# The order of GpSimd's work in a slot: root, copies, weight splits, then the four scatters of one chunk

**Profile.** How to read it: one execution, slowest core, us unless ns; L and a number is a source line. 1 busy time by engine, 2 the same in 40 slices (tenths; PEclk the granted TensorE clock), 3 DMA queues, 4 the chain that set the end, 5 groups by cost and what they waited for, 6 DMA issues and landing times.

```text
span 804.1 us, 18252 instructions
## 1 busy us (share of the span) xinstructions
PE 639.3 (80%) x4964; PEld 487.0 (61%) x4964; DVE 556.1 (69%) x1813; ACT 535.4 (67%) x1060; POOL 493.4 (61%) x892
## 2 busy tenths in 40 slices
PE   1687888888888988897889925699999999999400
PEld 0455666666666656565656624588888888888300
DVE  4567778768777777787786635477777777777346
ACT  3366867667766776786676815588888888888200
POOL 8343476656657575767576867077777677687700
PEclk9999999989999999999998966899999999999855
DMA  4766777658558676766575317787878777775078
GB/s 136 211 192 192 217 220 209 181 176 242 173 174 236 183 201 206 223 196 172 176 222 146 94 56 232 239 272 245 251 239 259 239 237 245 238 249 162 4 273 353
DMA packets 118905, 164.24 MB, mean 204 GB/s; under 512 B 22479, under 2 KB 77286, under 8 KB 118823
## 3 DMA queue, kind: packets, MB, share of 16 engines
q1 hardware_dynamic: 88711, 126.14, 51.1%
q10 hardware_dynamic: 21024, 20.06, 8.7%
q0 software_dynamic: 9088, 17.07, 6.7%
HBM read 73.07 MB, written 33.92 MB: 133 GB/s over the span
## 4 chain that ended last, share of the span: by engine, by line
PE 50%; issue 10%; DMA 9%; ACT 9%; ACTq 9%; POOL 6%; SPq 3%; DVE 3%; POOLq 0%; DVEq 0%
ACTq L1069 8%; PE bank L1261 4%; PE bank L1427 4%; PE bank L1412 4%; PE bank L1429 4%; PE bank L1415 4%; PE bank L1413 4%; PE bank L1428 4%; DMA qb<-negm 3%; DMA qb<-yd 3%; PE bank L1189 3%; PE bank L1276 3%; ACT pt L997 3%; PE bank L1249 3%; POOL xd L538 2%
## 5 line engine op out<-in xcount | busy, mean ns | idle before, releaser
L638 POOL DMA_INDIRECT yd<-vs,idt x156 | 165.0, 1058 | 86.3 <-DVE vs L949 47.9
L538 POOL DMA_INDIRECT xd<-rows,posi x128 | 128.8, 1006 | 109.7 <-DVE posi L800 79.9
L695 DVE TENSOR_REDUCE mx<-bank 128x4 f32<-128x480 f32 x256 | 159.7, 648 | 26.2 <-PE bank L1249 24.9
L997 ACT ACTIVATE pt<-bank,mcol 120x512 f32<-120x512 f32 x256 | 168.2, 690 | 11.5 <-PE bank L1261 11.3
L935 DVE TENSOR_TENSOR qb<-hid,qb 128x512 fp32r<-128x512 f32 x156 | 109.6, 703 | 72.2 <-ACT hid L1143 71.1
L1140 ACT ACTIVATE qb<-bank,btile 128x512 fp32r<-128x512 f32 x156 | 107.6, 690 | 37.1 <-PE bank L1429 29.3
L1261 PE MATMUL bank<-qb,dense 128*120 128x512 f32 x256 | 101.7, 467 | 15.5 <-DMA qb<-negm 9.9
L1143 ACT ACTIVATE hid<-bank,btile 128x512 f32<-128x512 f32 x156 | 106.3, 681 | 0.0
L1029 ACT ACTIVATE ots<-bank 128x512 f32<-128x512 f32 x64 | 38.2, 597 | 93.4 <-issue 45.7
L1249 PE MATMUL bank<-kb,dense 128*128 128x480 f32 x256 | 89.2, 431 | 4.9 <-DVE mx L695 2.6
L1276 PE MATMUL bank<-pt,vs 120*32 120x128 f32 x2048 | 70.8, 280 | 0.0
(11 more groups left out here) (169 smaller groups left out, 1547.3 us busy)
## 6 DMA issues: line engine op xcount, KB each, us to landing
kb<-wd SPq DMA_DIRECT2D x40, 512.0 KB, 5.4
qb<-wd SPq DMA_DIRECT2D x38, 512.0 KB, 5.2
qb<-dense SPq DMA_DIRECT2D x128, 128.0 KB
dense<-comp SPq DMA_DIRECT2D x64, 248.0 KB
kb<-dense ACTq DMA_DIRECT2D x128, 120.0 KB, 3.8
rows<-xd SPq DMA_DIRECT2D x39, 264.0 KB, 2.8
wd<-wsp SPq DMA_DIRECT2D x16, 512.0 KB
qb<-yd SPq DMA_DIRECT2D x16, 512.0 KB, 6.0
```

The costliest lines, as they stand in the source:

```text
L538: g.indirect_dma_start(xd, bass.IndirectOffsetOnAxis(ap=posi[r % 4][:, bk:bk + 1], axis=0), rows[r % 4][:, bk // 2, bk % 2, :], None, boun ...
L638: g.indirect_dma_start(yd, bass.IndirectOffsetOnAxis(ap=idt[k][:, j:j + 1], axis=0), yrow[p.parity][:, j, :], None, bounds_check=2 * NTOK ...
L695: v.tensor_reduce(mx[c % 2][:, :, gg, b], wide[m % 2][:, 0:J * KL].rearrange("p (j k) -> p j k", j=J), op=ALU.max, axis=AX.X).then_inc(w_f ...
L997: a.activation(pt[i % NP][:].rearrange("p j q -> p (j q)"), scores[t % 2][0:KL, :], ACT.Exp, bias=mcol[:, 2 * c + t // G:2 * c + t // G + ...
```

**Starting point.**

| | before |
|---|---|
| median of 3 runs | 805.78 us |
| profiled execution | 805.87 us, span 804.1 us |
| mean granted clock | 0.92 |
| busy: TensorE, VectorE, ScalarE, GpSimd | 639.3, 556.1, 535.4, 493.4 us |
| scatters to the experts' regions (L538) | 128, 128.8 us busy, 109.7 us idle before |
| scatters of results (L638) | 156, 165.0 us busy, 86.3 us idle before |

**Task.**

```python
# x: 64 x 128 tokens of 128 values; ctx: 64 x 120 x 128
x = x + attention(layernorm(x), ctx)         # 16 heads of 8, then @ Wo + bo
h = layernorm(x)
probs = softmax(h @ Wr.T)                    # 8 experts
topv, topi = top_k(probs, 2)
for e in range(8):                           # 128 -> 512 -> 128
    y_e = gelu(h @ W1[e] + b1[e]) @ W2[e] + b2[e]
x = x + sum_e(combine_e * y_e)               # combine: topv where e was chosen
```

**Modification.** Up to slot 32, a chunk's scatters were issued as two at the end of slot n (chunk n-4), one at the start of the next slot, and one behind the bias. Now all four of chunk n-5 stand at the end of slot n; the root stands first in the slot, then the copies, the bias and the weight splits. From slot 32 on the four scatters of chunk n-4 follow at a slot's end, as before.

```diff
-            def scatter(r, parts):
-
-                if 0 in parts:
-                    pool.wait_ge(pos_done, r + 1)
-                for bk in parts:
+            def scatter(r):
+
+                pool.wait_ge(pos_done, r + 1)
+                for bk in range(4):
...
-                late = chunk(n - 5) and n <= NCH
-                if late:
-                    scatter(n - 5, (2,))
+                if n <= NCH + 1:
+                    root(n)
+                if n == -3:
+                    pads(2)
+                    pads(3)
+                    set_up()
                 if chunk(n - 3):
                     copy_rows(n - 3)
                 if chunk(n):
                     if n == 0:
                         pool.wait_ge(bo_done, 2)
                     add_bias(n)
-                if late:
-                    scatter(n - 5, (3,))
-                if n <= NCH + 1:
-                    root(n)
-                if n == -3:
-                    pads(2)
-                    pads(3)
-                    set_up()
                 if n in WUNITS:
                     split_weights(WUNITS[n])
-                if chunk(n - 4):
-                    scatter(n - 4, (0, 1) if n < NCH else range(4))
+                if chunk(n - 5) and n <= NCH:
+                    scatter(n - 5)
+                if chunk(n - 4) and n >= NCH:
+                    scatter(n - 4)
```

**Estimate beforehand.** GpSimd was taken to be no bound in mid-stage, where nothing was expected, but to hold up TensorE's rows at the end of the stage; that term alone, +3 to +5 us, led to 809.5 us, range 799 to 820.

**Outcome.** Slower: a run takes 0.93% more time than it did.

The kernel after takes 812.53 us against 804.08 us (medians of 26 runs each); the ratio is 1.0093, with an interval of 1.0069 to 1.0117, so the change costs 7.5 us (0.93% of 804.08). Single executions of one kernel spread over some 13 to 16 us here. Every ratio leaves out the executions that lie more than 1.5% above the fastest of their kernel while the medians keep them, so that a ratio is not that of the two medians beside it (here these are 8.45 us apart), and in experiments F and G, where 7 of 23 executions of the kernel before are left out so and none of the changed kernel, the ratios come out on the large side.

A forecast was written before the change was run, and what follows sets the result against it.

The forecast's parts named there:

- In mid-stage I expect nothing: Attention slots: GpSimd loses 79.9 us of waiting for positions, but no other engine waited for them, so no effect.
- All inside their slack: Mid-stage slots: root a few us earlier, copies, bias and splits a little later, at no cost.
- The lag: End of stage: GpSimd one chunk further behind, by 6.1 us; chunk 30's last scatter ends near 500, about 5 us later.
- +3 to +5 us: End of stage: loads, eight tail writes and fourth tile's rows move by 5 us, less what the first tiles cover.
- The slower way that was named: Scatters start near the maxima copies' issue; 0.4 us lost in each of 28 slots gives 820 us; over 1% slower: 0.30.
- The faster way: Attention slots: scatters move away from key-block copies, shortening them by tenths of a us per slot: 797 us; over 1% faster: 0.15.

The follow-up runs named there:

- F: The whole change, but with the lag of one chunk made up in slot 28 instead of 32, against the kernel before: 809.0 against 806.27 us, ratio 1.0052.
- G: The kernel before with 3.2 us of GpSimd idling in each of slots 8 to 27, against the kernel before: 808.07 against 806.27 us, ratio 1.007.

**Why the prediction was right in direction, and where its size missed.**

**The main cause.** The forecast was 809.5 us, 3.7 us above the 805.78 us then known; measured were 812.53 against 804.08 us, 7.5 us by the ratio. The direction and the place of the loss were right, its size was about half, and the range of 799 to 820 us was wide enough to hold it. The new order leaves GpSimd one chunk of scatters behind when the attention slots end, and there it works almost without a gap and its last scatters release the rows that TensorE waits for. Measured from slot 32's averages, the last scatters of chunk 30 end 3.9 us later (34.8 against 30.9) and the fourth tile's rows come 4.8 us later (55.9 against 51.1). Another kernel with the old order at the end, with idling in the middle slots alone, had the fourth tile at 50.9. With the new order in slots 28 and on alone, the fourth tile was as late (56.2) and the kernel 4.4 us slower (1.0 to 8.0). With the old order and 5.3 us of idling in slot 32 the fourth tile was 5.5 us late and the kernel 3.4 us slower (0.2 to 6.6). With the lag made up in slot 28 the fourth tile came 3.4 us nearer again. So that the lag costs time at the end is shown, its share of the 7.5 us only within these wide intervals.

**"In mid-stage I expect nothing", since nobody waited for GpSimd.** The mechanism held for what the trace shows: the 79.9 us of waiting for positions turned into waiting for averages, 104.3 us in all, others waited for GpSimd once, for 0.6 us, and slot 32's averages come at 462.9 us against 463.9 before. But the step as a whole is not confirmed, and it is the step that probably missed. Three kernels that put the root first in the middle of the stage and have no lag at the end all came out slower than before: new order up to slot 23 only, ratio 1.0026; new order with the scatters of chunk n-4, 1.0039; lag made up in slot 28, 1.0052. The first alone isn't clear of 1 and the other two hardly are; together they point to some 2 to 4 us that the last slots' lag doesn't explain. The new order in slots 28 and on alone cost 4.4 us and up to slot 23 alone 2.1, together 6.5 of the 7.5 us, each with an interval of some 4 us to either side. Where these 2 to 4 us arise stays open: the traces, one execution each, reach slot 32 anywhere between 459.5 and 467.7 us, old and new orders mixed, and that spread hides 3 us. One wait is a lead and no more: from 60 to 470 us TensorE waited 32.3 us for ScalarE's `xT`, and 30.5, 32.0 and 35.1 us in those three kernels, against 24.3 before, and 25.3 and 29.8 us in two others whose middle slots have the old order. A part may lie in the end of the stage too, since these three kernels reach the fifth tile 1.9 to 2.7 us later than before.

**"All inside their slack."** The root was to come a few us earlier, the copies, bias and splits a little later, at no cost. The slack is real but not free. With 3.2 us of idling put into each of 20 middle slots of the old order, the kernel was 5.6 us slower by the ratio and 3.8 by the means of all executions, 6 to 9 in 100 of what was put in, and ScalarE then waited for the root 24.3 us, where it had not waited in those slots. So a wait of GpSimd's that nobody answers for still leaves a reader of its next result close behind.

**The lag: 6.1 us at slot 31, of which about 5 reach the last scatter of chunk 30.** Right in kind, somewhat large. The root of slot 31 and chunk 26's scatters were done at 467.04, 4.2 us behind slot 32's averages, where they had been done 1.3 us ahead of them: 5.5 us. At chunk 30 it was 3.9, as waits of before were filled up, one of 2.01 us between two scatters and some short ones. The times themselves: 458.7 and 468.7 were worked out for the ends of slots 30 and 31, and 457.27 and 467.04 were measured.

**"+3 to +5 us" at the end**, by which the loads, the zero writes and the fourth tile's rows were to move. The third tile's rows could be loaded 4.0 us later, the fourth tile's came 3.84 us later on the clock of the span, both inside the range. The range stood for this term alone, with the middle of the stage set to zero, and the whole effect was 7.5 us. In the profiled pair another 1.4 us follows, between the fourth tile and the fifth, 7.8 us before and 9.2 after. It goes with the granted clock: after the idling TensorE's matmuls of 512 columns take 0.63 us each at a granted clock of 0.50, the 1.2 GHz level, until 517.6 us before and 524.4 after, and 0.39 us from then on at the 2.4 GHz level. Over eight kernels this stretch was between 7.7 and 9.2 us; it was 7.7 with the new order in the last slots alone, and it did not follow the idle time ahead of it (6.75 us of idling and 7.7, 6.90 and 8.9). The Trainium skill, page TensorE: Matmul & The Clock Gate, section The HAM clock gate, says that one and the same kernel had different numbers of slow matmuls at its start in different runs. No kernel here has two traces; between the eight kernels the slow stretch behind the idling differs in a like way.

**The slower way that was named, scatters that meet the maxima copies.** If the scatters' start beside the copies of the row maxima (`qb<-negm`) had cost 0.4 us in each of 28 slots, the time would have been 820 us. They do meet: in one slot the first scatter starts at 302.81 us and the copy's issue at 302.85. Yet TensorE waited 17.4 us for these copies, and 18.8 before. The 0.4 us a slot didn't come, and over the eight traces these waits lay between 10.6 and 18.8 us, so that the difference says nothing of the order. The faster way, shorter copies of the key blocks (`kb<-dense`), brought next to nothing: from issue to landing they take 3.7 us, and 3.9 before, and no time was won.

**What a release costs behind the scatter.** Between the end of chunk 30's last scatter on GpSimd and the load it releases lay 3.8 us before and 5.0 after, and 3.8 to 5.2 over the eight traces; it was 5.1 with the old order at the end and idling in the middle slots. So the 1.2 us between before and after need not come from the order. The Trainium skill, page DMA: Bandwidth & Descriptors, section on the anatomy of one DMA from GpSimd, puts most of such a DMA's fixed time, about 2 us, on the receipt of the last write, longest for DRAM. The measured time is larger, and it varies by more than 1 us between two executions with the same code in the last slots.

**What to carry to other kernels.**

Read an engine's slack at the place where its backlog is paid for, not on average: GpSimd waited 3 us in each middle slot and hardly at all in the last four, so a reordering that only defers work by one unit is paid for where the pipeline drains. Even in the middle, waiting time is not free: of 64 us of idling put there, 4 to 6 us came back. If work is to be deferred, catch up before the last slots; making up the lag four slots earlier brought the fourth tile 3.4 us forward, though what it gained in time can hardly be told from noise. And measure such a stretch from a landmark at its own start, as executions differ by more than the effect long before it.

**What the runs showed of the hardware.**

One indirect scatter of 128 rows takes GpSimd 0.97 us and the next follows 0.30 us later, so eight in one run took 10.0 us (471.65 to 481.66). In the kernel before one gap between two scatters of a chunk was 2.01 us; none of that size stood in the same place after. Where a scatter waits for GpSimd's own last small operation, the profile shows 0.80 to 0.81 us of idling ahead of it, in place of 0.30. The program of one core has a wide spread here, 798 to 815 us in 26 runs of the kernel before. The traces put it ahead of the fifth tile: from there on, eight kernels need 281.3 to 281.7 us.
